# Scores of an attention layer from 32-row fp32 tiles in four PSUM banks, without restacking through DRAM

### What is the reference?

```python
Q = _apply_rope(proj(Wq, bq), cos, sin)   # the odd elements of each head become zero
K = _apply_rope(proj(Wk, bk), cos, sin)
scores = jnp.einsum('bhqd,bhkd->bhqk', Q, K) * (1.0 / jnp.sqrt(hs))
scores = jnp.where(causal, scores, -1e10)
att = jax.nn.softmax(scores, axis=-1)
y = jnp.einsum('bhqk,bhkd->bhqd', att, V)
h = h + einsum('bth,oh->bto', y, Wo) + bo
...
# FFN: argmax of the gate picks one expert per token, two layers with an exact gelu
```

### Which lines change?

The queries and keys stay in fp32 in the layout in which the rotation leaves them, 32 rows for four heads. ACT writes four copies of the keys, each masked to one head in four. Scores and maxima are computed by matmuls of 32 rows, four row groups r with one PSUM bank each; bank r holds heads 4r to 4r+3. The same four banks hold, in turn, the maxima's first part, their last part, the transposed maxima, the scores of one head in four with the queries' last 37 columns, and the scores of the other three. The split, the two trips by DMA, VectorE's masking and the two separate pairs of banks are gone; V's projection shares the bank of the keys. VectorE's gate of a text batch is done two batches later instead of one, and the order of work on each engine is rewritten. The rest of the removed lines can be read in the kernel above.

```diff
             w_load(0, 0)
             w_load(1, 1)
-            def unstack(b, par, half):
-                sp.wait_ge(rope.sem, rope.at(b, "lo"))
-                sp.sem_inc(spare, 1)
-                sp.wait_ge(rope_hi.sem, rope_hi.at(b))
-                sp.wait_ge(stk_in[par], STK * Steps.LEAD + half * STK)
-                sp.sem_inc(spare, 1)
-                for w in range(2):
-                    for a in range(2):
-                        sp.dma_start(scr[par][w, a].rearrange("p g n -> g p n"), parts[par][:, a, w, :])\
-                            .then_inc(scr_w[par], 16)
-            def stack(b, par, half):
-                sp.wait_ge(scr_w[par], half * SCR + SCR)
-                sp.wait_ge(sps.sem, sps.at(b - 2))
-                sp.sem_inc(spare, 1)
-                for a in range(2):
-                    sp.dma_start(stk[par][64 * a:64 * a + 64, 0, :, :].rearrange("p g n -> p (g n)"),
-                                 scr[par][0, a].rearrange("p g n -> p (g n)").unsqueeze(0)
-                                 .to_broadcast([2, 32, GRP * T])).then_inc(stk_in[par], 16)
-                    sp.dma_start(stk[par][64 * a:64 * a + 64, 1, :, :].rearrange("p g n -> p (g n)"),
-                                 scr[par][1].rearrange("c p g n -> (c p) (g n)")).then_inc(stk_in[par], 16)
             def keep(b, buf):
...
+        banks = ctx.enter_context(nc.psum_tensor("banks", [P, 8, 512], f32))
+        bank = [banks[:, i, :] for i in range(8)]
+        bQ, bK, bD, bS, bY = bank[0], bank[1], bank[2], bank[3:7], bank[7]
+        S0 = 3
+        turn = (bank[3], bank[4], bQ, bK)
         tokrows = nc.dram_tensor("tokrows", (B * T, 2 * D), f32, kind="Internal").ap()
...
             normalise_txt(1, 1)
...
+            def keys_by_head(b, par):
+                act.wait_ge(rope.sem, rope.at(b))
...
+                act.activation(vv2[par][0:Q2, :, 0:HD], bK[0:Q2, D:2 * D].rearrange("p (h n) -> p h n", h=HEADS), ACT.Copy,
                                scale=1 / WS).then_inc(v_ok.sem, 1)
...
+            def exps_last(b):
+                act.wait_ge(sps.sem, sps.at(b, "b"))
                 act.wait_ge(yps.sem, yps.at(b - 1))
...
+                act.activation(pr.rearrange("p (r j) n -> p r j n", r=GRP)[:, :, GRP - 1, :], banks[:, S0:S0 + GRP, 0:T],
+                               ACT.Exp, bias=zero[:, :], scale=SC).then_inc(ex.sem, 1)
+                act.activation(pr2[0:Q2, :, :].rearrange("p (r j) n -> p r (j n)", r=GRP),
+                               banks[0:Q2, S0:S0 + GRP, T:T + GRP * Q2],
+                               ACT.Exp, bias=zero[0:Q2, :], scale=SC).then_inc(ex.sem, 1)
+            def exps(b):
+                act.wait_ge(sps.sem, sps.at(b, "a"))
+                for r in range(GRP):
+                    act.activation(pr[:, GRP * r:GRP * r + GRP - 1, :],
+                                   bS[r][:, 0:(GRP - 1) * T].rearrange("p (j n) -> p j n", j=GRP - 1),
+                                   ACT.Exp, bias=zero[:, :], scale=SC).then_inc(ex.sem, 1)
             def turned(b):
...
             def batch(t, par, half, prev=True, ahead=2):
...
+                exps_last(t)
+                exps(t)
                 if prev:
                     turned(t - 1)
...
                 if ahead == 2:
...
+                    keys_by_head(t + 2, par)
+                for k in range(2):
+                    w_scale(t, par, half, k)
+                    w_high(t, par, k)
                 if ahead >= 1:
                     maxima(t + 1, 1 - par)
...
                 if ahead == 2:
                     v_rows(t + 2, par)
...
                                        ALU.add, ALU.mult).then_inc(rope.sem, 1)
                 if a == 1:
                     dve.wait_ge(rope.sem, rope.at(b, "ko"))
...
+                    dve.wait_ge(sps.sem, sps.at(b - 2))
+                    v.tensor_tensor(rot[par][:, :, :], rot_a[:, :, :], rot_b[:, :, :], ALU.subtract)\
+                     .then_inc(rope.sem, 1)
+            def maxima(b):
+                dve.wait_ge(mps.sem, mps.at(b, "a"))
+                for g in range(2):
+                    v.tensor_reduce(mx_a[:, 2 * g:2 * g + 2, 0:GRP],
+                                    banks[:, S0 + 2 * g:S0 + 2 * g + 2, :].rearrange("p r (j n) -> p r j n", j=GRP),
+                                    AX.X, ALU.max).then_inc(mx.sem, 1)
+                dve.wait_ge(mx.sem, mx.at(b, "a1"))
+                v.tensor_copy(mx_a[:, :, GRP:2 * GRP], mx_a[:, :, 0:GRP]).then_inc(mx.sem, 1)
+                dve.wait_ge(mps.sem, mps.at(b, "b"))
+                for g in range(2):
+                    v.tensor_reduce(mx_b[:, 2 * g:2 * g + 2, :],
+                                    banks[:, S0 + 2 * g:S0 + 2 * g + 2, 0:2 * T].rearrange("p r (e n) -> p r e n", e=2),
+                                    AX.X, ALU.max).then_inc(mx.sem, 1)
+                dve.wait_ge(mx.sem, mx.at(b, "b1"))
+                for u in range(2):
+                    own = slice(QB * u, QB * u + QB)
+                    v.tensor_copy(mx_w[own, :, 0:2 * GRP].rearrange("p r (c j) -> p r c j", c=2)[:, :, :, 2 * u:2 * u + 2],
+                                  mx_b[own, :, :].unsqueeze(2).to_broadcast([QB, GRP, 2, 2])).then_inc(mx.sem, 1)
             def maxima_low(b, par):
                 dve.wait_ge(nm_hi.sem, nm_hi.at(b))
...
+                v.scalar_tensor_tensor(nm[par][:, :], bS[0][:, 0:T], nm_rest, nm[par][:, :], ALU.mult, ALU.add)\
+                 .then_inc(nm_lo.sem, 1)
             def normalise(b):
...
+            def batch(t, par, half, before, prev=2, ahead=2, img=None):
+                if prev >= 1:
                     normalise(t - 1)
                 if ahead == 2:
...
+                    rotate(t + 2, 0, par)
+                    rotate(t + 2, 1, par)
+                if prev >= 1:
+                    turned(t - 1)
+                if prev >= 2:
+                    gate(t - 2, 0, par, t - 2)
                 if img is not None:
                     m = img_rows(img)[1]
...
+                    residual_rows(img, 1, 2, bK, 16 * (L + IPB * img), h_img[0:m, img, :], m)
                     statistics(img, 1, 2, m)
...
                 if ahead >= 1:
...
+                    maxima(t + 1)
+                    maxima_low(t + 1, 1 - par)
+                if prev >= 1:
+                    residual_rows(t - 1, 0, 1 - par, bQ, 16 * L + before * 16, text_rows(t - 1))
+                    statistics(t - 1, 0, 1 - par)
                 if img is not None:
                     gate(img, 1, 2, B + img, img_rows(img)[1])
...
             dve.wait_ge(wsplit_a, 3)
             dve.wait_ge(ld_c, 16)
             for b in range(2):
...
+                rotate(b, 0, b)
+                rotate(b, 1, b)
+            v.tensor_copy(sel[:, :, :], selcol.unsqueeze(2).to_broadcast([P, GRP, P])).then_inc(sel_ok, 1)
+            maxima(0)
+            transposed_txt(1)
             maxima_low(0, 0)
             dve.wait_ge(txt_bo.sem, txt_bo.at(B // TG - 1))
             dve.wait_ge(ld_rows, 16)
             dve.wait_ge(img_rs, 1 + IT)
...
+            batch(0, 0, 0, 0, prev=0)
+            batch(1, 1, 0, 0, prev=1)
             with dve.Fori(0, 2) as i:
...
+                    pe.wait_ge(v_ok.sem, v_ok.at(b - 1))
                 bk = (bQ, bK)[a]
                 for eo in range(2):
                     m = 2 * a + eo
...
+            def group(r):
+                return slice(RG * r, RG * r + RG)
+            def maxima(b, par):
                 pe.wait_ge(kz_ok.sem, kz_ok.at(b))
...
+                for r in range(GRP):
+                    pe.wait_ge(ex.sem, ex.at(b - 1, f"a{r}"))
+                    mm(bS[r][:, :], identb, mask_a.unsqueeze(1).to_broadcast([P, GRP, P]), start=True, stop=False,
+                       skip_group_check=True)
+                for r in range(GRP):
+                    last = mm(bS[r][:, :], rot[par][group(r), 0, 0:P], kz[par][group(r), :, 0:P], start=False, stop=True,
                               skip_group_check=True)
                 last.then_inc(mps.sem, 1)
+            def maxima_last(b, par):
+                for r in range(GRP):
+                    pe.wait_ge(mx.sem, mx.at(b, f"a{r // 2}"))
+                    mm(bS[r][:, 0:2 * T].rearrange("p (e n) -> p e n", e=2)[:, :, QB0:T], identb,
+                       mask_b.unsqueeze(1).to_broadcast([P, 2, QB]), start=True, stop=False, skip_group_check=True)
+                for u in range(2):
+                    for r in range(GRP):
+                        last = mm(bS[r][QB * u:QB * u + QB, 0:2 * T], rot[par][group(r), 0, QB0:T],
+                                  kz[par][group(r), 2 * u:2 * u + 2, :], start=False, stop=True, skip_group_check=True)
+                last.then_inc(mps.sem, 1)
             def maxima_rows(b):
+                def flat32(x):
+                    return x[:, :, :].rearrange("p r n -> p (r n)")
                 pe.wait_ge(mx.sem, mx.at(b, "w1"))
...
```

(147 more changed lines are left out.)

271 lines of the change are left out of this document (52 added, 219 removed).

### Where does the old version spend its time?

The page is one execution under the profiler, slowest core; times in us unless marked ns, Lnnn a source line. Parts: engine busy times, 40 slices in busy tenths (PEclk is TensorE's granted clock), DMA queues, the critical chain, the costliest instruction groups (busy, mean ns, idle before and its releaser), DMA issues.

```text
span 358.0 us, 9861 instructions
## 1 busy us (share of the span) xinstructions
PE 269.0 (75%) x3273; PEld 196.9 (55%) x3274; DVE 225.0 (63%) x564; ACT 134.6 (38%) x286; POOL 116.6 (33%) x147
## 2 busy tenths in 40 slices
PE   0820491479999898989898975215989898897993
PEld 0510380156758575766665654115767686676873
DVE  0778875455677787786878786772654454554541
ACT  1026445034737455545555453001323232222430
POOL 5818465102232231413133330213043432335112
PEclk9975576599999999999999999555999999999899
DMA  5794001141413232232411001003111112111100
GB/s 158 255 365 183 0 2 44 45 143 23 129 47 114 86 81 116 74 129 60 147 49 41 27 33 52 34 16 88 31 48 44 53 44 70 44 44 51 43 7 2
DMA packets 13904, 27.04 MB, mean 76 GB/s; under 512 B 6114, under 2 KB 8642, under 8 KB 12596
## 3 DMA queue, kind: packets, MB, share of 16 engines
q1 hardware_dynamic: 11700, 20.60, 17.7%
q0 software_dynamic: 2176, 6.07, 5.6%
HBM read 21.26 MB, written 5.89 MB: 76 GB/s over the span
## 4 chain that ended last, share of the span: by engine, by line
PE 39%; DVE 20%; DMA 18%; issue 9%; POOL 5%; SPq 4%; ACT 2%; DVEq 1%; POOLq 1%; ACTq 0%
DMA stk<-scr 8%; PE bank L1301 6%; DMA shared<-tokrows,from_ids 6%; PE bank L1423 5%; PE bank L1232 3%; PE bank L1425 3%; PE bank L1424 3%; PE bank L1265 2%; DMA h_txt<-tok_tab,ids_sb 2%; DVE shared L887 2%; POOL h_txt L442 2%; PE bank L1233 2%; SPq L383 2%; PE bank L1240 2%; PE bank L1271 2%
## 5 line engine op out<-in xcount | busy, mean ns | idle before, releaser
L741 ACT ACTIVATE junk<-bank,col 128x128 f32<-128x128 f32 x112 | 32.0, 368 | 91.6 <-PE bank L1425 91.6
L526 POOL TENSOR_TENSOR wl<-shared,wh 128x1024 f16<-128x1024 f32 (+1 forms) x16 | 34.0, 2129 | 66.5 <-ACT wh L683 66.5
L1423 PE MATMUL bank<-probs,wh 128*128 128x128 f16 x224 | 51.0, 236 | 1.1 <-issue 1.0
L1424 PE MATMUL bank<-probs,wh 128*128 128x128 f16 x224 | 49.7, 230 | 0.0
L1425 PE MATMUL bank<-probs,wl 128*128 128x128 f16 x224 | 49.6, 229 | 0.0
L658 ACT ACTIVATE probs<-bank,lnp 128x495 f32<-128x495 f32 (+1 forms) x48 | 29.8, 623 | 37.2 <-PE bank L1272 36.9
L1127 DVE CAST probs<-junk 128x512 f16<-128x512 f32 x28 | 12.0, 427 | 40.2 <-ACT junk L741 40.2
L568 POOL DMA_INDIRECT out<-shared,to_ids x14 | 14.1, 1008 | 63.5 <-DVE shared L1137 50.7
L895 DVE TENSOR_REDUCE mx_a<-bank 128x4 f32<-128x512 f32 x32 | 22.0, 688 | 18.7 <-PE bank L1233 18.6
L1436 PE MATMUL bank<-wh,probs 128*128 x112 | 30.6, 273 | 1.8 <-issue 1.0
L1271 PE MATMUL bank<-nm,sel 128*37 128x37 bf16 (+1 forms) x256 | 31.5, 207 | 0.0
(11 more groups left out here) (183 smaller groups left out, 680.9 us busy)
## 6 DMA issues: line engine op xcount, KB each, us to landing
shared<-w_exp SPq DMA_DIRECT2D x8, 1024.0 KB, 7.0
stk<-scr SPq DMA_DIRECT2D x32, 82.5 KB
tokrows<-rows SPq DMA_DIRECT2D x8, 256.0 KB, 2.0
scr<-parts SPq DMA_DIRECT2D x32, 41.2 KB
rb<-rows_b SPq DMA_DIRECT2D x1, 1026.0 KB, 13.3
shared<-w_small SPq DMA_DIRECT2D x1, 1024.0 KB, 8.8
shared<-patches SPq DMA_DIRECT2D x3, 296.0 KB, 4.0
shared<-w_patch SPq DMA_DIRECT2D x3, 256.0 KB, 4.7
```

Source lines behind the costliest of these rows:

```text
L526: pool.tensor_tensor(wl[:, bass.ds(n * WN + c, WN // 2)], wst[par][:, c:c + WN // 2], wh[:, bass.ds(n * WN + c, WN // 2)], ALU.subtract).t ...
L741: act.activation(gf[:, n, :], bank[1 + n // 4][:, (n % 4) * P:(n % 4 + 1) * P], ACT.Gelu, bias=col[:, bass.ds(e * KF + (6 + n), 1)], scale ...
L1423: mm(o, wh[:, bass.ds(at, P)], xs[par][:, 0, k, :], start=k == 0, stop=False)
L1424: mm(o, wh[:, bass.ds(at, P)], xs[par][:, 1, k, :], start=False, stop=False)
```

### What were the times without the change?

| | |
|---|---|
| time, median of 3 | 362.74 us (361.15 to 364.59) |
| the profiled execution's own time | 359.86 us |
| its span | 358.0 us |
| TensorE matmul busy | 269.0 us, 75% |
| VectorE busy | 225.0 us, 63% |
| ScalarE (ACT) busy | 134.6 us, 38% |
| GpSimd (POOL) busy | 116.6 us, 33% |
| chain that ended last | PE 39%, DVE 20%, DMA 18% (stk<-scr alone 8%), issue 9% |

### Faster or slower?

New time over old: 1.0169, so slower.

| | before | after |
|---|---|---|
| median of the compared executions | 363.46 us (4; 361.15 to 364.59) | 369.48 us (4; 368.27 to 370.03) |
| ratio, 95% interval | | 1.0169 (1.011 to 1.0229) |
| span of the profiled execution | 358.0 us | 366.3 us |
| TensorE matmul busy | 269.0 us | 250.5 us |

The trips through DRAM are gone, and TensorE has less to do; the kernel is slower all the same, by 1.1 to 2.3 per cent, so whether it loses 2 per cent is not settled. Some executions of any of these kernels come out longer, and a ratio with an interval compares the fast ones alone.

A forecast was written before the change was run, and what follows sets the result against it. The prediction took a serial loop over four shared banks, not TensorE, to bound: 20.7 us a batch against 19.30. About 17 us lost and 8.5 won made it about 8 slower: 370 us, range 351 to 388.

The forecast's parts named there:

- The start: Before the first batch: without split, DRAM trip and restacking, the first batch comes about 8.5 us earlier.
- Tiles of 32 rows side by side: Scores and maxima on TensorE: four tiles at once cut its batch work to about 13 us; one after another, beyond 390.
- A steady batch of 20.7 us: Steady batch: steps sharing four banks form a serial loop whose terms sum to 20.7 us against 19.30.
- a gate's reductions: VectorE's gate of an older batch in the loop: four 0.42 us reductions plus two small steps, 2.6 us.
- four exps: Exps of 495 elements a row in the loop of a steady batch: four take 2.7 us.
- the handoffs between engines: Waits from engine to engine in the loop of a steady batch: a dozen, 1.2 us together.
- the two early exps: Exps of 660 and 592 elements a row in the loop of a steady batch: 1.7 us.
- the turned outputs: VectorE work before the reductions, waiting for ACT behind the exps: 1.6 us of the loop.
- About 17 us lost over the stage: Whole stage: about 17 us lost, against 8.5 won, so net about 8 slower.
- drain gates on VectorE: End of the stage: the last batch still has gates to finish on VectorE; no size given.
- the serial loop over shared banks: Rival for the combined run: the loop itself lengthens the last batches; last stretch over 18 us, stage over 150; no chance given.
- the expected 2 per cent less: Whole kernel in the combined run: 2 to 2.5 per cent faster than the kernel before.

### Why was the prediction right on the outcome and wrong on the place?

The forecast of 370 us met the measured 369.48, and by luck: two errors of about 10 us, one each way, cancelled.

**The start: right.** Without the split and the trip through DRAM the first batch was to start 8.5 us earlier; the first low part of the maxima, after which the first batch's scores can start, came at 65.93 instead of 74.57 us, 8.64 earlier. That it fits to 0.14 us is chance: in five traces of kernels with this same start it came between 62.55 and 68.24 us, 6.3 to 12.0 earlier than in the one trace of the kernel before.

**Tiles of 32 rows side by side: right.** If the four row groups run at once, TensorE's work in a batch was to fall to about 13 us. First a 128-row matmul of 165 columns on the chain of the kernel before, then eight fp32 matmul instructions of the four row groups, of as many columns, on the chain of the kernel after:

```profile
138.53 0.07 PE bank L1272
...
145.83 0.32 PE banks L1188 x8
```

At 0.07 us each, eight one after another would take 0.56 us (an estimate from the first row); they end within 0.32. TensorE's busy time in a batch fell from 18.31 to 15.24 us, and it no longer bounds.

**A steady batch of 20.7 us: wrong, it is 18.7, quicker than the 19.30 before.** This is the step of the prediction that failed. Scores and maxima take turns in the same four banks, so a batch was to become a loop in which each step waits for the one before, and so it is. The chain of one batch of the kernel after, cut to its long pieces:

```profile
146.22 0.37 PE banks L1188 x8
...
147.19 1.79 ACT probs L621 x3
...
149.18 0.46 ACT yT L631
...
151.14 0.34 DVE junk L894
...
152.45 0.10 DVE mx_a L831
152.55 1.04 issue
153.59 1.22 DVE mx_a L831
...
155.15 0.83 PE banks L1170 x16
...
156.76 0.85 DVE mx_b L838
...
158.84 0.50 ACT nm L637
```

But the predicted terms went by mean times of single operations, added up with a handoff of 0.1 us each. Operations in a row on one engine overlap: a gate's reductions, 0.42 us each, are 0.34 us apart on the chain and the gate takes 2.1 us, not 2.6; four exps take 2.37 us and not 2.7; the handoffs between engines are mostly 0.02 to 0.05 us, about 0.4 in all and not 1.2. These three are 1.6 of the 2 us; the two early exps (1.45 us, not 1.7) and the turned outputs (1.4, not 1.6) are most of the rest.

**About 17 us lost over the stage: the sum held (16.8, from 144.84 to 161.65 us), its place didn't.** The stage here runs from that first low part to the last batch's normalisation. The prediction doesn't add the 17 up. By its loop of 20.7 us the five steady batches were to lose about 7; they won 3.0 instead, the first batch lost 3.1, and the last two lost 16.7. That the last batch would drain gates on VectorE was predicted, without a size. That GpSimd's subtractions would meet a gate, that batch 6 would lose 5.3 us too, and that TensorE's clock would fall was not.

**The main cause of the measured 1.7 per cent: in the last two batches VectorE's queue holds everything up.** They lose 16.7 us, where all that lies ahead of them wins 8.5. The maxima of the next batch, and in the last batch the last normalisation, stand on VectorE behind the gates of older batches, and three things lengthen that queue:

- ACT has no keys to mask in these batches and comes to the expert weights earlier (6.6 us after its first exps began in batch 6, 8.2 in batch 5), so GpSimd's subtractions of 2.13 us now run during the gate: a reduction of 0.42 us became 2.41 and a sum of 0.16 became 1.95. With GpSimd's subtractions left out in these two batches alone, the stage fell by 7.71 us.
- The place of the gate. In the changed kernel it stands behind the turned outputs (yT), for which VectorE sits idle 4.5 us in batch 6 and 5.2 in batch 7. Moved ahead of them in these two batches, it took 7.75 us off the stage, and the kernel was level with the kernel before (0.9935, interval 0.9856 to 1.0014). This and the collision overlap: a moved gate isn't met by GpSimd any more. VectorE's timeline of the changed kernel:

```profile
187.00 0.69 DVE L864 SCALAR_TENSOR_TENSOR yT<-x,col,yT 128x165 f16<-128x165 f32 x2 [4.47 <-ACT yT L631]
...
214.56 0.69 DVE L864 SCALAR_TENSOR_TENSOR yT<-x,col,yT 128x165 f16<-128x165 f32 x2 [5.20 <-ACT yT L631]
```

- TensorE's clock. It fell to half after TensorE had waited for VectorE since 190.4 us, and stayed there for most of the last batch. With extra matmuls in those waits the clock stayed at 1.00 up to 217 us, and 4.40 us of the stage came back.

With all three removed (GpSimd's subtractions left out, the gate moved, the extra matmuls added) and the last normalisation moved ahead of two gates, the two last batches took 33.5 us, against 49.5 in the changed kernel and 32.8 in the kernel before. So the serial loop over shared banks isn't what made them long. The whole kernel then took 1.0029 (0.9966 to 1.0093) of the time before and not the expected 2 per cent less, because the single buffer of the image rows and its 10.45 us store became the next wait: VectorE sat idle 9.2 us for it, where it had waited 0.4 in the changed kernel. That wait was seen in the trace, and no run removed it.

The Trainium skill, in "SBUF — State Buffer", section "SBUF: two separate sides", says that VectorE and GpSimd share one pair of SBUF ports, held by one of them for a whole instruction, and that a VectorE operation with two SBUF inputs waits for a GpSimd operation that reads SBUF. The trace agrees: the gate's reductions (rows and weights, both in SBUF) went from 0.42 to 2.41 us, and reductions out of PSUM kept their 1.2 us each during such a subtraction (1.22 us from 153.59 us in a steady batch).

Batch 0's 3.1 us are part loop and part clock, which was 0.72 in the window of 66 to 72 us. From its low part to its first exps it took 3.33 us, against 2.30 in a steady batch at 1.00, so by estimate about 1.0 of the 3.1 us is the clock; no run tried it.

### What carries over to other kernels?

Add up a chain from how far apart operations stand on the chain, not from their mean times. When work is taken off one engine, look at what then runs earlier on the others: here ACT's missing work in the last batches moved GpSimd's subtractions onto VectorE's gate. And look at the first and last rounds of a pipeline by themselves; here five steady rounds won 3.0 us and the last two lost 16.7.

### What did the runs show of the hardware?

- A VectorE copy of 16 fp32 elements a partition within SBUF took 0.17 to 0.20 us alone and 0.88 to 1.98 us while GpSimd subtracted two SBUF operands; reductions from PSUM at the same time were not slowed (1.2 us for 1024 elements a partition).
- TensorE's granted clock went from 1.00 to 0.73 and 0.50 within the windows of 190 to 196 us, when TensorE had been idle since 190.4 us; in the last batch, in which TensorE worked between waits, it stayed at 0.50 until about 220 us. Extra matmuls in the waits kept it at 1.00 up to 217 us.
- The store of three groups of 37 rows of 2 KB took 10.45 to 10.51 us on the chain in all seven traces with the change. While only such a store ran, DMA moved 26 GB/s at a share of 0.07 of the 16 engines, about that of one engine (window of the kernel after; PE, PEld, DVE, ACT, POOL, PEclk, DMA, GB/s). 222 KB at that rate are 8.5 us, by estimate most of the wait:

```profile
208.00:210.00 2.00, 2.00 (x24) 1.08 (x26) 1.33 (x2) 0.00 (x0) 0.00 (x0) 0.50 0.07 26
```
